# One-core attention and expert layer: head products between the first projections, latents split by blocks, router work between query steps

## The chip, the cores and the metric

The kernel runs on one core of a Trainium2 chip. The metric is device time in microseconds of one execution; less is better. Engines in this text: TensorE (PE, with its weight loads PEld), VectorE (DVE), ScalarE (ACT), GpSimd (POOL), and SyncE (SP), which here issues DMAs.

## What is computed

Four sequences of 512 tokens with 256 features are normalised; their attention and their expert layer are added to the input:

```python
x = L0_attn_h
xn = _layernorm(x, axis=-1)
x = x + _L0_attn_ref(xn, ...) + _L0_ffn_ref(xn, ...)
# attention
q_a = rms_norm(h @ w_q_a, g_q_a)                     # 256 -> 192
q = (q_a @ w_q_b)                                    # 16 heads of 128 + 64
kv_a = h @ w_kv_a                                    # 64 latent + 64 rotary
kv_nope = rms_norm(kv_a[..., :64], g_kv_a)
kv = kv_nope @ w_kv_b                                # per head 128 keys, 128 values
attn = softmax(causal((q_nope.k_nope + rope(q_pe).rope(k_pe)) * scale))
out = (attn @ v) @ w_o
# experts
logits = xf @ router_w.T
scores = softmax(logits); top 8 of 64, shares divided by their sum
# each expert takes its first 64 tokens: down(silu(gate(x)) * up(x)), weighted, added per token
```

## The kernel before

The 2048 tokens stand in 16 blocks of 128; a batch is four blocks. Each engine runs its own program, in the order in which it is written, and the engines meet at semaphores (`wait_ge`, `then_inc`). The order is written out by hand; no scheduler changes it. The parts that matter here:

- **First projections** (`first`, L1053 to L1068). x comes in four groups, is normalised by VectorE (`statistics`, `normalise`), transposed by TensorE (`x_t`, copied out by `xt_out`) and multiplied block by block with the joined weights of query latents (192), key latents (64), rotary keys (64) and router (64). ScalarE copies each block out of PSUM and sums its squares (`first_out`); VectorE takes the eight best router values and the latents' squares (L767 to L773).
- **Heads** (L1073 to L1113). Since keys and values come from one latent of 64, the weights of each head are joined once: `head_t` transposes four pieces of a head's weights, ScalarE copies them out (L582), `head_products` forms query times key weights and value times output weights. ScalarE writes the fp16 high part of each product, VectorE the rest (`values_out_low`, `combined_low`). Between heads ScalarE and VectorE do the work of the latents, all sixteen blocks in one go or in fours: root and reciprocal of the norms (L568, `rsqrt`), query latents split in two fp16 parts (`qa_high`, `qa_low`), rotary keys (POOL, L425 to L432), keys split (L601, L603, L824, L825), and the router's softmax, choice and shares (L819, L821, L835 to L841, POOL L437 and L441). Transposing DMAs on SP's queue bring the split latents and keys to their layout (`queries_across`, `keys_across`).
- **Query steps** (`queries`). 64 steps, one for each block and four heads: `project` (five 128x512 products on TensorE), `rotate` (VectorE, L860), `four_heads` (ScalarE, L624), `rope` (POOL, L476 and L478), `q_t` (TensorE, four transposes), `q_high` (ScalarE) and `q_low` (VectorE). Projections run three steps ahead, rotations two. Batches 0 and 3 are straight-line code, batches 1 and 2 a hardware loop with register addresses. Between the steps of the first three batches VectorE searches each expert's first 64 tokens in 18 half-rounds (`first_of_halves`); in the last batch eight more rounds (`first_of_all`), two DMAs and `row_numbers` follow.
- After step 63 come the attention over 256 units with the experts between them, and the output. The change doesn't touch this part.

## Time and profile before

| | us |
|---|---|
| median of 3 runs | 579.75 |
| lowest and highest | 579.53, 579.86 |
| the profiled execution's own time | 577.59 |
| its span | 575.7 |
| PE busy in the span | 530.1 |
| DVE busy | 415.0 |
| ACT busy | 350.6 |
| POOL busy | 325.6 |

The span begins with the first instruction and ends with the last. The profiled execution is 2.2 us shorter than the median of the timed runs, and 1.9 us longer than its span. Busy time of TensorE is modelled, since matmuls are pipelined. A duration on one line may cover several instructions (x4, x8), and consecutive instructions of one engine overlap a little.

### The profile page before, as it was taken

Reading aid. Unit: us, or ns where it says so; the run is one execution under the profiler, and the core shown is the slowest. Engines: PE = TensorE matmul, PEld = TensorE weight load, DVE = VectorE, ACT = ScalarE, POOL = GpSimd, SP = SyncE. Lnnn points to the kernel's source line nnn. Section 1 sums busy time; section 2 is a strip of 40 time slices with the busy share of each in tenths; the row PEclk is TensorE's granted clock in tenths of the full one; section 3 lists DMA queues with packets and bytes.
Section 4 is the critical chain, followed back from the end, with each engine's and each line's share of the span. In section 5 each row is a group of like instructions: output and inputs, shape, how many; then the busy total and the mean of one; then the engine's idle time right before and its main releaser. Section 6 shows DMA issues by size and latency. Waiting matters only on the chain.

```text
span 575.7 us, 12457 instructions
## 1 busy us (share of the span) xinstructions
PE 530.1 (92%) x4010; PEld 360.2 (63%) x4010; DVE 415.0 (72%) x1114; ACT 350.6 (61%) x1059; POOL 325.6 (57%) x461
## 2 busy tenths in 40 slices
PE   2979997998989879999999999999999999999895
PEld 1645553555555556667666677657776666777784
DVE  5657754989889777787878887878877888783111
ACT  2765633756566666777776777767777777773000
POOL 0023014888788844667655676556676555763653
PEclk9995557999999999999999999999999999999999
DMA  8997634000000130553433535234443434322774
GB/s 271 203 351 239 119 78 118 2 2 0 1 0 1 3 105 13 121 107 78 99 86 74 113 75 113 74 76 100 82 105 88 99 75 94 94 31 30 233 207 138
DMA packets 76009, 56.11 MB, mean 97 GB/s; under 512 B 28592, under 2 KB 74544, under 8 KB 75696
## 3 DMA queue, kind: packets, MB, share of 16 engines
q1 hardware_dynamic: 68816, 45.51, 29.2%
q0 software_dynamic: 6144, 9.44, 10.0%
q8 instruction: 32, 0.52, 0.4%
q10 hardware_dynamic: 992, 0.43, 0.3%
q14 instruction: 25, 0.20, 0.1%
HBM read 38.86 MB, written 13.34 MB: 91 GB/s over the span
## 4 chain that ended last, share of the span: by engine, by line
PE 46%; DVE 7%; POOL 7%; issue 5%; DMA 2%; ACT 1%; POOLq 0%; SPq 0%; DVEq 0%; ACTq 0%
PE psum L1177 13%; PE psum L1188 10%; PE psum L1156 5%; PE psum L1158 5%; PE psum L1157 5%; PE psum L1208 4%; DVE small L934 3%; POOL work L459 2%; POOL work L510 2%; PE psum L1218 2%; POOL work L512 1%; PE psum L1160 1%; PE psum L1201 1%; DVE queries L868 1%; DMA first_by_slot<-first_tokens 1%
## 5 line engine op out<-in xcount | busy, mean ns | idle before, releaser
L459 POOL TENSOR_SCALAR work<-work,small 128x32 f32<-128x32 f32 (+15 forms) x224 | 111.2, 505 | 113.3 <-DVE small L940 112.9
L651 ACT ACTIVATE work<-psum,small 128x512 f32<-128x512 f32 (+3 forms) x256 | 132.1, 526 | 11.7 <-DVE small L934 10.6
L934 DVE TENSOR_REDUCE small<-psum 128x2 f32<-128x832 f32 (+15 forms) x128 | 92.4, 722 | 36.0 <-PE psum L1160 33.7
L1177 PE MATMUL psum<-constants,work 128*128 128x128 f32 x640 | 96.3, 280 | 5.0 <-POOL work L459 3.7
L1177 PEld LDWEIGHTS psum<-constants,work 128*128 128x128 f32 x640 | 69.3, 141 | 33.3 <-issue 16.3
L1124 PE MATMUL psum<-work 128*128 128x512 f16 x320 | 81.6, 389 | 3.5 <-issue 3.5
L1188 PE MATMUL psum<-work,values 128*64 128x256 f32 x640 | 80.8, 381 | 2.5 <-DVE work L951 1.4
L659 ACT ACTIVATE work<-psum 128x512 f32<-128x512 f32 (+3 forms) x128 | 56.1, 438 | 35.2 <-PE psum L1177 34.9
L951 DVE COPY work<-psum 128x512 f32<-128x512 f32 (+3 forms) x128 | 62.0, 484 | 17.3 <-PE psum L1177 15.1
L1156 PE MATMUL psum<-keys_t,queries 128*128 128x448 f16 (+15 forms) x256 | 69.9, 279 | 1.4 <-DVE queries L868 1.4
L1158 PE MATMUL psum<-keys_t,queries 128*128 128x448 f16 (+15 forms) x256 | 69.9, 279 | 0.0
L1157 PE MATMUL psum<-keys_t,queries 128*128 128x448 f16 (+15 forms) x256 | 69.9, 279 | 0.0
L624 ACT ACTIVATE work<-psum 128x512 f32<-128x512 f32 x64 | 38.3, 599 | 41.7 <-DVE work L860 40.1
L1188 PEld LDWEIGHTS psum<-work,values 128*64 128x64 f32 x640 | 44.9, 137 | 26.8 <-DVE work L951 9.7
L476 POOL TENSOR_TENSOR work<-work,constants 128x256 f32<-128x256 f32 x64 | 46.7, 729 | 25.3 <-ACT work L624 25.2
L466 POOL DMA_INDIRECT moe_sums<-work,indices x32 | 51.7, 1614 | 8.7 <-issue 5.7
L868 DVE TENSOR_TENSOR queries<-psum,queries 128x512 f16<-128x512 f32 (+1 forms) x64 | 43.7, 683 | 12.2 <-ACT queries L629 12.1
L651 ACT ACTIVATION_READ_ACCUMULATOR work<-psum,small 128x1 f32 x256 | 52.1, 203 | 0.0
L1124 PEld LDWEIGHTS psum<-work 128*128 128x128 f16 (+1 forms) x320 | 31.8, 100 | 30.4 <-issue 7.8
L478 POOL TENSOR_TENSOR work<-work 128x256 f32<-128x256 f32 x64 | 46.5, 727 | 5.0
L1160 PE MATMUL psum<-causal_mask,identity_bf 128*128 128x32 bf16 (+3 forms) x256 | 49.3, 199 | 0.0
L1131 PE MATMUL psum<-constants,work 128*128 128x128 f32 x256 | 39.4, 276 | 8.8 <-POOL work L478 8.6
(140 smaller groups left out, 932.4 us busy)
## 6 DMA issues: line engine op xcount, KB each, us to landing
work<-in_L_ffn_w_gate_dram SPq DMA_DIRECT2D x32, 192.0 KB, 3.1
work<-in_L_ffn_w_up_dram SPq DMA_DIRECT2D x32, 192.0 KB, 3.7
work<-in_L_ffn_w_down_dram SPq DMA_DIRECT2D x32, 192.0 KB, 3.9
moe_sums<-queries SPq DMA_DIRECT2D x1, 4224.0 KB, 16.8
work<-moe_sums SPq DMA_DIRECT2D x32, 128.0 KB, 2.4
queries<-in_L_attn_h_dram SPq DMA_DIRECT2D x4, 512.0 KB, 9.1
queries<-in_L_attn_w_o_dram SPq DMA_DIRECT2D x1, 2048.0 KB, 28.9
token_rows<-work SPq DMA_DIRECT2D x1, 2048.0 KB, 21.6
```

Source lines behind the costliest of these rows:

```text
L459: pool.tensor_scalar(x, x, rinv[:, g % 4, s:s + 1], 1.0, ALU.mult, ALU.mult).then_inc(s_nrm[s], 1)
L651: ins = act.activation(PR[g % 4][:, s, 0:n], bank[:, 2 * (g % 2) + s, 0:n], ACT.Exp, bias=nmax[:, g % 4, s:s + 1], accum_out=sums[:, g % 4 ...
L659: act.activation(PT[:, c, 1, 0:n], bank[:, 5, 0:n], ACT.Copy).then_inc(s_pte[1], 1)
L934: dve.tensor_reduce(nmax[:, g % 4, :], bank[:, x:x + 2, 0:keys(t)], AX.X, ALU.max, negate=True)\
L951: dve.tensor_copy(PT[:, c, 0, 0:n], bank[:, 4, 0:n]).then_inc(s_pte[0], 1)
L1124: ins = pe.matmul(bank[:, n, :], x, w[c], start=(k == 0), stop=(k == 4))
L1156: pe.matmul(o[:, 0:nk], q[0], k[0], start=True, stop=False)
L1157: pe.matmul(o[:, 0:nk], q[0], k[1], start=False, stop=False)
L1158: pe.matmul(o[:, 0:nk], q[1], k[0], start=False, stop=True)
L1160: ins = pe.matmul(o[:, nk - QT:n], identb[:, :], maskb[:, 0:n - nk + QT], start=False, stop=True, skip_group_check=True)
L1177: ins = pe.transpose(bank[:, 4 + s, k * P:(k + 1) * P], PR[g % 4][:, s, k * P:(k + 1) * P], ident)
L1188: ins = pe.matmul(bank[64 * s:64 * s + 64, 6, 0:2 * P], V[:, b * QB + k, :], PT[:, :, s, k * P:(k + 1) * P], start=(k == 0), stop=(k == bl ...
```

## The change

The heads move into the loop of the first projections: from block 1 on, each block is followed by one head's transposes and the products of the head before it (two heads behind blocks 7 and 13), by the table `HEADS_BEFORE`. The weights come in halves of eight heads, with the last two x groups between them. The key scale `g_kv_a` goes into the heads' weights: VectorE scales the key columns of eight heads at a time (`key_weights`), and ScalarE and VectorE scale the value products. The copied transposes (`WT`) lie in the space of the keys, and all products pass through banks 6 and 7. Norms, latents and key rotations are done for a batch of four blocks as soon as its blocks are there, and each latent split is two blocks a step. The key splits' low parts go from VectorE to POOL. What belongs to the last batch, and the router's exponentials, sums and shares, goes between the query steps. The steps are straight-line code for all four batches, in the order of batches 1, 2, 0, 3, and the 18 half-rounds of the search lie between steps 8 and 46.

```diff
@@ constants @@
+QORDER = (1, 2, 0, 3)
+HEADS_BEFORE = [0, 0, 1, 2, 3, 4, 5, 6, 8, 9, 10, 11, 12, 13, 15, NH, NH]
+def place(i):
+    return QORDER[i // 16], i % 16
...
@@ tiles @@
-        WT = [x_sb.rearrange("p j n -> p (j n)")[:, 3 * NB * E + 320 * n:3 * NB * E + 320 * n + 320] for n in range(2)]
+        WT = [KT[:, n, :].bitcast(F32)[:, 0:320] for n in range(2)]
...
@@ SyncE @@
+            load_x(0)
+            sp.dma_start(cst[:, :], consts[:, 0:C_MASK]).then_inc(s_cst, 16)
+            sp.dma_start(late_c, consts[:, C_MASK:C_W]).then_inc(s_cst, 16)
+            load_x(1)
+            load_heads(0)
+            load_out(0)
+            load_x(2)
+            load_heads(1)
+            load_x(3)
+            load_out(1)
...
-            queries_across(0)
-            keys_across(0, s_khi)
-            keys_across(1, s_klo)
-            for g in range(1, QB):
+            for g in (0, 1, 2):
                 queries_across(g)
-            sp.wait_ge(s_rowsw, 1)
-            sp.dma_start(rows_v[:, :, R_WT:R_W], ROWS[:, :, R_WT:R_W]).then_inc(s_rowsd, 16)
+            sp.wait_ge(s_vo, NH)
+            for g in (0, 1, 2):
+                keys_across(g)
+            queries_across(3)
+            keys_across(3)
...
@@ GpSimd @@
+            def token_keys(n):
+                pool.wait_ge(s_sel, n + 1)
+                pool.tensor_tensor(SELK[:, :, n, :], SELK[:, :, n, :], cst[:, C_KEY + 8 * n:C_KEY + 8 * n + 8].unsqueeze(2)
                                    .broadcast_to([P, 8, E]), ALU.mult).then_inc(s_selk, 1)
+            for g in range(3):
+                for part in range(4):
+                    key_rope(g, part)
+                if g > 0:
+                    for part in range(2):
+                        key_low(g - 1, part)
+                if g == 2:
+                    token_keys(0)
...
+            for i in range(4 * NB):
+                if i == 4:
+                    token_keys(1)
+                if i in (6, 8, 10, 12):
+                    key_rope(3, i // 2 - 3)
+                if i in (14, 16):
+                    key_low(2, i // 2 - 7)
+                if i in (20, 22):
...
@@ ScalarE @@
+            for j in range(NB):
+                g = j // 4 - 1
+                if j in (4, 8):
+                    root(j // 4 + 1)
+                if j in (2, 6, 10):
+                    xt_out(j // 4 + 1)
+                first_out(j)
+                for hd in heads_at(j):
+                    wt_out(hd)
+                    if hd > 0:
+                        heads_high(hd - 1)
+                if j == 14:
+                    heads_high(NH - 1)
+                if j % 4 == 0 and g >= 0:
+                    scale_root(g)
+                if j % 4 >= 2 and g >= 0:
+                    qa_high(2 * j - 12 - 4 * g)
+                    qa_high(2 * j - 11 - 4 * g)
+                if j in (9, 13):
+                    keys_high(j // 4 - 2)
+                if j in (5, 7):
+                    rope_high(j // 6)
...
+                    if i == 4:
+                        scale_root(3)
+                    if i == 6:
+                        keys_by_expert()
+                    if i == 10:
+                        keys_high(2)
+                    if 2 <= i < 18:
+                        shares_exp(i - 2)
+                    if i in (9, 11, 13, 15):
+                        qa_high(i // 2 + 8)
+                    if i == 17:
+                        keys_high(3)
+                    if 21 <= i < 29:
+                        shares_out(2 * i - 42)
+                        shares_out(2 * i - 41)
+                    if i == 4 * NB - 1:
...
@@ VectorE @@
+            def key_weights(h):
+                a = slice(8 * h, 8 * h + 8)
+                dve.wait_ge(s_whead[h], 48)
+                dve.tensor_scalar(WKV[0:RK, a, 0:NOPE], WKV[0:RK, a, 0:NOPE], gk[0:RK, :], None, ALU.mult).then_inc(s_wk, 1)
...
+            def scales(g):
+                a = slice(4 * g, 4 * g + 4)
+                dve.wait_ge(s_rsd, g + 1)
+                rsqrt(rr[:, :, a], rsd[:, :, a], rv[:, :, a], rt[:, :, a]).then_inc(s_rr, 1)
+                dve.wait_ge(s_rr, g + 1)
+                for j in range(4 * g, 4 * g + 4):
+                    dve.tensor_scalar(V[:, j, :], AL[:, j, A_KV:A_PE], rr[:, 1, j:j + 1], None, ALU.mult).then_inc(s_v, 1)
...
+            def heads_low(hd):
+                if hd % 2 == 1:
+                    n = hd // 2
+                    dve.wait_ge(s_hivo, n + 1)
+                    low_scaled(WVO[:, 1, n, :], bank[:, 6, 0:H], gk, WVO[:, 0, n, :]).then_inc(s_lovo, 1)
+                if hd % 4 == 3:
+                    r = hd // 4
+                    a = slice(8 * (r // 2) + r % 2, 8 * (r // 2) + 8, 2)
+                    dve.wait_ge(s_hic, 2 * r + 2)
+                    low_scaled(heads(WC0[:, 1, :])[:, a, 0:64], heads(bank[:, 7, 0:256], 4), gs[:, 0:1],
+                               heads(WC0[:, 0, :])[:, a, 0:64]).then_inc(s_loc, 1)
+                    low_scaled(heads(WC1)[64:P, a, 0:64], heads(bank[0:64, 7, 256:512], 4), gs[0:64, 1:2],
+                               heads(WC1)[0:64, a, 0:64]).then_inc(s_loc, 1)
...
+            key_weights(0)
             for j in range(NB):
+                g = j // 4 - 1
+                if j % 4 == 0 and g >= 0:
+                    variances(g)
+                if j in (2, 6):
+                    statistics(j // 4 + 2)
+                for hd in heads_at(j):
+                    if hd > 0:
+                        heads_low(hd - 1)
+                if j in (4, 8):
+                    normalise(j // 4 + 1)
+                router_max(j)
+                if j == 14:
+                    heads_low(NH - 1)
+                if j % 4 == 1 and g >= 0:
+                    scales(g)
+                if j % 4 == 2 and g >= 0:
+                    without_best(g)
+                if j == 4:
+                    key_weights(1)
+                if g >= 0 and j % 4 >= 2:
+                    qa_low(2 * j - 12 - 4 * g)
+                    qa_low(2 * j - 11 - 4 * g)
+                if j == 11:
+                    chosen(0)
+                if j in (7, 9):
+                    rope_low(j // 8)
...
+                    if i == 0:
+                        without_best(3)
+                        below_max(0)
+                        below_max(1)
+                    if i == 1:
+                        chosen(1)
+                    if i == 3:
+                        variances(3)
+                    if i == 5:
+                        scales(3)
+                    if i in (12, 14, 16, 18):
+                        qa_low(i // 2 + 6)
+                    if 18 <= i < 21:
+                        expert_shares(i - 18)
+                    if i == 8:
+                        dve.wait_ge(s_key, 2)
+                    n = (i - 8) * 18 // 39
+                    if 8 <= i < 47 and n != (i - 9) * 18 // 39:
+                        first_of_halves(n // 2, n % 2)
...
@@ TensorE @@
+                if hd % 8 == 0:
+                    pe.wait_ge(s_wk, hd // 8 + 1)
+                w, n, k = WT[hd % 2], hd // 2, hd % 4
+                if k == 0:
+                    after(pe, s_loc, hd // 2)
+                pe.matmul(bank[:, 7, k * 64:(k + 1) * 64], w[:, 0:P], w[:, RQ:256], start=True, stop=True)
+                ins = pe.matmul(bank[0:64, 7, 256 + k * 64:320 + k * 64], w[:, P:RQ], w[:, RQ:256], start=True, stop=True)
+                if k == 3:
                     ins.then_inc(s_cmb, 1)
-                if n >= 2 and hd % 2 == 0:
-                    pe.wait_ge(s_lovo, n - 1)
+                if hd % 2 == 0:
+                    after(pe, s_lovo, n)
                 r = 64 * (hd % 2)
-                pe.matmul(bank[r:r + 64, n % 2, 0:H], w[:, 256:320], WO[:, x, :], start=True, stop=True)\
...
+            for j in range(NB):
+                if j in (2, 6, 10):
+                    x_t(j // 4 + 1)
+                first(j)
+                for hd in heads_at(j):
+                    head_t(hd)
+                    if hd > 0:
+                        head_products(hd - 1)
+                if j == 14:
```

How rows move, on TensorE in the first stage. Before, four blocks' products (L1058, two a block) stand between transposes of x (L1050), and the heads (from L1078) follow behind all of them:

```order
L1058 MATMUL psum<-queries 128x384 x8
L1050 MATMUL psum<-constants,work 128x128 x8
L1058 MATMUL psum<-queries 128x384 x8
L1050 MATMUL psum<-constants,work 128x128 x8
L1058 MATMUL psum<-queries 128x384 x12
L1078 MATMUL psum<-constants,queries 128x128
L1079 MATMUL psum<-constants,queries 128x64
L1080 MATMUL psum<-constants,queries 128x64
L1081 MATMUL psum<-constants,queries 128x64
```

Now, from the transposes of the second x group on, rows of blocks and heads alternate (L1216 a block, L1227 to L1230 a head's transposes, L1241 to L1249 the products of the head before):

```order
L1208 MATMUL psum<-constants,work 128x128 x8
L1216 MATMUL psum<-queries 128x384 x2
L1227 MATMUL psum<-constants,queries 128x128
L1228 MATMUL psum<-constants,queries 128x64
L1229 MATMUL psum<-constants,queries 128x64
L1230 MATMUL psum<-constants,queries 128x64
L1241 MATMUL psum<-keys_t 128x64
L1242 MATMUL psum<-keys_t 64x64
L1249 MATMUL psum<-queries,keys_t 64x256
L1216 MATMUL psum<-queries 128x384 x2
```

The head's seven rows stand between two blocks.

On ScalarE at the query steps. Before, the last head's copies (L582 to L616) are followed by steps of two rows, L624 (`four_heads`) and L629 (`q_high`):

```order
L582 ACTIVATE queries<-psum 128x320
L586 ACTIVATE w_values_out<-psum 128x256
L614 ACTIVATE work<-psum,queries 128x8x64
L616 ACTIVATE work<-psum,queries 64x8x64
L624 ACTIVATE work<-psum 128x512 x3
L629 ACTIVATE queries<-psum 128x4x4x32
```

Now (L697 and L702 are the same two), exponentials of one block (L713) stand in every step from step 2, and the root of the last batch (L641) in step 4, each behind a table load where the function changes:

```order
L697 ACTIVATE work<-psum 128x512
L713 ACT_TABLE_LOAD
L713 ACTIVATE queries<-queries 128x64
L702 ACTIVATE queries<-psum 128x4x4x32
L697 ACTIVATE work<-psum 128x512
L713 ACTIVATE queries<-queries 128x64
L702 ACTIVATE queries<-psum 128x4x4x32
L697 ACTIVATE work<-psum 128x512
L641 ACT_TABLE_LOAD
L641 ACTIVATE queries<-queries 128x2x4
L713 ACT_TABLE_LOAD
L713 ACTIVATE queries<-queries 128x64
```

Three table loads lie within three steps, where the router's one stood between the heads.

On VectorE at the same place. Before, a step has L860 (`rotate`) and L868 (`q_low`), and every second or third step a piece of the search:

```order
L868 TENSOR_TENSOR queries<-psum,queries 128x4x4x32
L876 COPY small<-constants 1x1
L880 MATCH_REPLACE queries<-eight_keys,queries 128x1024
L881 COPY first_of_halves<-eight_keys 128x8
L860 TENSOR_TENSOR work<-psum,constants 128x256
```

Now (L1003 and L1011 are the same two), the last batch's reciprocal roots (L847 to L851) and latents (L901) stand in step 5:

```order
L1003 TENSOR_TENSOR work<-psum,constants 128x256
L1011 TENSOR_TENSOR queries<-psum,queries 128x4x4x32
L847 RECIPROCAL queries<-queries 128x2x4
L848 TENSOR_TENSOR queries<-queries 128x2x4
L849 TENSOR_TENSOR queries<-queries 128x2x4
L850 TENSOR_SCALAR queries<-queries 128x2x4
L851 TENSOR_TENSOR queries<-queries 128x2x4
L901 TENSOR_SCALAR values<-queries 128x64 x4
```

These rows stood ahead of the first step.

## Rows read from the trace of the kernel before

**Rows 1.** Busy us of PE, PEld, DVE, ACT, POOL by stage; granted clock, DMA share

```profile
13.00:43.00 30.00, 26.07 (x96) 16.15 (x96) 19.24 (x100) 20.49 (x75) 3.87 (x3) 1.00 1.05 284
...
43.00:97.00 54.00, 50.03 (x184) 26.82 (x185) 33.86 (x93) 26.53 (x55) 10.49 (x10) 0.53 0.60 149
...
97.00:121.60 24.60, 24.50 (x144) 14.44 (x142) 22.33 (x49) 16.79 (x31) 21.56 (x31) 1.00 0.01 1
```

**Rows 2.** TensorE alone, in stretches: busy us (instructions), granted clock, DMA share

```profile
43.00:44.00 1.00, 0.57 (x4) 0.89 1.08 386
...
95.00:96.00 1.00, 1.00 (x7) 1.00 0.80 222
...
197.00:201.00 4.00, 2.06 (x14) 1.00 0.01 4
```

**Rows 3.** Instructions in order of time, first stage: start, duration, engine, line

```profile
13.37 4.36 PE L1058 MATMUL psum<-queries 128*128 128x384 f32 x8 [1.41 <-ACT queries L546]
...
17.56 1.04 PE L1050 MATMUL psum<-constants,work 128*128 128x128 f32 x8
...
18.43 5.33 PE L1058 MATMUL psum<-queries 128*128 128x384 f32 x16
```

**Rows 4.** In order of time: heads at half clock, first query projections

```profile
47.65 0.48 PE L1078 MATMUL psum<-constants,queries 128*128 128x128 f32 x1
...
53.02 0.48 PE L1078 MATMUL psum<-constants,queries 128*128 128x128 f32 x1
...
89.77 7.03 PE L1124 MATMUL psum<-work 128*128 128x512 f16 x20 [3.46 <-issue]
```

**Rows 5.** TensorE, first transposes of query steps 0, 16 and 48

```profile
96.64 0.60 PE L1131 MATMUL psum<-constants,work 128*128 128x128 f32 x4
...
121.59 0.65 PE L1131 MATMUL psum<-constants,work 128*128 128x128 f32 x4
...
177.62 0.55 PE L1131 MATMUL psum<-constants,work 128*128 128x128 f32 x3 [0.76 <-POOL work L478]
```

**Rows 6.** VectorE's copy in the loop and its search; POOL's group over the query stage

```profile
129.14 0.59 DVE L881 COPY first_of_halves<-eight_keys 128x8 f32 x1
...
133.01 1.21 DVE L878 MAX8 eight_keys<-queries 128x8 f32<-128x1024 f32 x1
...
L476 POOL TENSOR_TENSOR work<-work,constants 128x256 f32<-128x256 f32 x62 | 45.2, 729 | 11.9 <-ACT work L624 11.8
```

**Rows 7.** Loads and stores: issue in order of time; landing times and durations by line

```profile
2.25 1.65 SPq L297 DMA_DIRECT2D queries<-in_L_attn_h_dram  x3
...
5.86 1.50 SPq L303 DMA_DIRECT2D queries<-in_L_attn_w_kv_b_dram  x1
...
DMA to landing us min/median/max: 4.5/9.1/11.2
...
DMA to landing us min/median/max: 25.0/25.0/25.0
...
9.99 0.43 DVE L730 BATCH_NORM_STATS2 queries<-queries 128x6 f32<-128x256 f32 x1
...
31.44 10.71 SPq L314 DMA_DIRECT2D token_rows<-work  x1
...
L328 SPq DMA_TRANSPOSE work<-queries x16: 1176/1244/2173, 55.5 to 84.7; - x16
```

**Rows 8.** The same reduction sixteen times, and the POOL product beside its last

```profile
L770 DVE CUSTOM_DVE_ANT_0 queries<-queries x16: 196/206/2255, 27.9 to 39.3; 128x64 f32<-128x64 f32 x16
...
39.13 2.34 POOL L426 TENSOR_TENSOR queries<-queries,constants 128x1024 f32<-128x1024 f32 x1 [38.01 <-ACT queries L551]
```

**Rows 9.** ScalarE's table load; from first rotation to the end of POOL's second operation

```profile
67.35 1.28 ACT L610 ACT_TABLE_LOAD   x1
...
92.17 0.42 DVE L860 TENSOR_TENSOR work<-psum,constants 128x256 f32<-128x256 f32 x1 [2.74 <-PE psum L1124]
...
94.19 0.72 POOL L478 TENSOR_TENSOR work<-work 128x256 f32<-128x256 f32 x1
```

485 lines of the change are left out of this document (236 added, 249 removed).

## The prediction

> **What bounds the kernel now.** I read the busy times by stage first [rows 1], then the granted clock around its two steps [rows 2], then single instructions in order of time. Three stages are touched: first projections (13 to 43 us), head products and latent splits (43 to 97), query steps (97 to 206). From 206 to the end at 575.7 nothing is rewritten, and I leave those 370 us as they are.
>
> In the first stage TensorE is the limit: the row of 13 to 43 has PE at 26.1 of 30 us, and the missing 3.9 are one hole at its end, where the heads' first product waits for ScalarE. One block costs 5.33 / 4 = 1.33 us at full clock [rows 3]. The hole has a second effect: in the microsecond behind it the granted clock falls from 2.4 GHz (mean 0.89 in 43 to 44) to 1.2, and it is 1.00 again in 95 to 96, after five microseconds of 512-column fp16 products [rows 2, 4]. So all sixteen heads run at half clock, 53.02 - 47.65 = 5.37 us for two, 2.69 each [rows 4]. PE is "busy" 50.0 of 54 us there, DVE 33.9, ACT 26.5 and POOL 10.5 [rows 1]: slow work on one engine while three are half idle.
>
> The query steps are balanced on PE and POOL. Between 96.64 and 121.59 sixteen steps take 24.95 us, 1.56 each; the next thirty-two take 56.03, 1.75 each [rows 5]. Same arithmetic: these two batches run in a loop with register addresses, and there the 8-key copy takes 0.59 us. POOL's two rotary operations of 0.73 us fill 1.46 of every step [rows 6].
>
> **Part 1: first projections and heads in one stage.** PE work at full clock: two blocks before any head end at 13.37 + 4.36 = 17.7 [rows 3]. Then the first head needs its half of the weights and VectorE's scaling of them. Statistics of the second x group start at 9.99 without waiting, so that group has landed. Today the last x group lands by about 3.4 + 11.2 = 14.6 and the three head loads by 5.86 + 25.0 = 30.9, 16.3 us for all three [rows 7]. Half of that is 8.1: 10 + 8.1 = 18 us. The scaling is a 1024-column operation; DVE's search of that width takes 1.21 us [rows 6], so about 19.3. PE is idle for some 2 us.
>
> After that: 14 blocks x 1.33 = 18.6; three sets of eight transposes at 1.04 = 3.1 [rows 3]; sixteen heads at half of 2.69 = 21.5. Sum 43.3, end at 63. That halving is an estimate: the transposes and products are array time, but between them stand semaphore latencies that don't halve. The bounds are 1.35 and 1.6 per head (+4 us).
>
> The others fit beside it. ACT was busy 20.5 + 26.5 us in both stages [rows 1]; it keeps about 41, the last batch's splits, the exponentials and the key copy leaving it, and starts at 16: 57. DVE was busy 19.2 + 33.9; without 5 us that were waits for POOL [rows 8], about 8 us of router work and latent splits that go behind, and 2.4 us of key splits that go to POOL, it has some 37 left, of which 34 behind the weights: 56. With all three so close, in-order queues make them wait for each other. I walked them block by block with these durations: PE waits for DVE's two low parts before it may rewrite bank 7 at every fourth head (about 1 us, four times), and for the normalising of the last x group, which now stands behind head and latent work in DVE's row (1.7 us). I add 6 us: projection of query step 0 at 69, between 66 (nothing waits) and 74. Today it starts at 89.8 [rows 4].
>
> POOL's key rotations, cut into sets of four blocks, now lie beside DVE work. The trace shows what that can do: a DVE reduction with two SBUF operands has a median of 0.21 us, and the one that met POOL's 2.34 us product took 2.26 [rows 8]. POOL has about 11 us of such work in the stage (three sets of 2.2, four splits of 0.73, one 1.22). If half of it blocks DVE, DVE ends at 61 instead of 56, still under PE's 63: covered, but without reserve; that is the 74.
>
> From the first projection to the first transpose of step 0 it was 96.64 - 89.77 = 6.9 us at half clock [rows 4, 5]. At full clock it is about 1.2 us of products, then rotate, copy and two POOL operations, 2.75 us (92.17 to 94.91) [rows 9], plus 1 us because DVE still has latents to split: 5. So 69 + 5 = **74 instead of 96.6: -22.6 us**.
>
> The SP queue is moved too. The rows of the last x group are ready near 48 instead of before 31.4 [rows 7], and behind them transposing DMAs of 1.24 us go out. The batch that comes first now is batch 1, ten transposes behind: with 2 us for the store's issue and 1.3 for each, 51 + 13 = 64, under 69. What covers it is 5 us thick. If the row store takes the 10.7 us of issue that it took beside the zero fill, they land at 75 and the steps start 5 us later.
>
> **Part 2: query steps.** Today the first 48 take 177.62 - 96.64 = 81.0 us [rows 5]. The floor is 1.51 x 48 = 72.5 (an estimate: POOL's 1.46 and its two issue gaps; the straight-line batch, waits included, has 1.56). Added:
> - POOL, the engine with no slack: one key operation of 1.22, one set of rotations 2.2, four splits of 0.73: 6.3 us, all on the path.
> - The eighteen half-searches (1.2 us on DVE each) are squeezed into 39 steps. In the straight-line batch six of them cost 24.95 - 24.2 = 0.13 us each, in the looped ones 28.0 - 24.2 = 0.64 each. All steps are straight-line code now; being denser, I take 0.25: 4.5 us, between 2.3 and 11.5.
> - ACT: exponentials start at step 2, a root stands at step 4, exponentials again: three table loads of 1.28 us in place of one [rows 9]. ACT uses 1.2 of 1.5 us a step, so most is absorbed; 1 us is not.
> - DVE 8 us of router and latent work, 0.58 us of slack a step over 20 steps: covered unless it waits for POOL.
>
> 72.5 + 6.3 + 4.5 + 1 = 84: **+3 us**, between -2 and +15. The last sixteen steps keep their chain: eight search rounds, two DMAs, row numbers. No change.
>
> The Trainium skill, "ScalarE: Activation LUTs", section on what ACT_TABLE_LOAD costs, puts about 2.66 us on each switch, a drain included. The trace has 1.28 for the load and no row of a drain [rows 9]; by the page two more switches would be 5.3 us instead of 2.6, and the sum would be up to 2.7 us longer.
>
> **Sum.** The profiled execution took 577.6 us, 2.2 less than the median of 579.75. 577.6 - 22.6 + 3 = 558.0; on the median's scale 560.
>
> **Rivals.**
> B, the clock: the merged stage runs at 1.2 GHz. For it: heads alone never brought the clock back in 51 us though PE was busy. Against it: half the merged stage is 384-column products, beside which the clock rose at the start (its first eight matmuls took 4.36 us, the next sixteen 5.33 [rows 3]) and stayed; and once up it stays up when PE is busy only 2.06 of 4 us [rows 2]. What took it away was four idle microseconds; the wait for weights is 2, and 4 if the loads come late. Price: each us of full-clock work costs one more. The whole stage: 43.3, and 2 more in the three projections, gives 603; it decides against the change from 19.6 / 43.3 = 45% of the stage on.
> The Trainium skill, "TensorE: Matmul & The Clock Gate", section on PE-mode transpose, says that transposes don't count towards the raised clock. Four of a head's seven instructions are transposes, as are the x transposes; by that rule B gains weight, and its time is the 603 above.
> C, the clock is lost in the wait for weights and comes back within the stage: a quarter to a half of it, +11 to +22, 571 to 582.
> D, the query steps clog: each half-search costs 0.64 (11.5 us), and half of DVE's 8 us is exposed because it meets POOL's lock: 72.5 + 11.5 + 6.3 + 1 + 4 = 95, +15 instead of +3: 572. For it: [rows 8] and DVE at 22.3 of 24.6 us [rows 1]. Against: these operations are few, one every other step.
> That the change does not do what it says would be C with late weights: the heads wait for DMA instead of hiding.
>
> **Chances.** Forecast 0.60 (its own range 552 to 570), D 0.14, C 0.15, B 0.11. C lies faster by a third, about the same 0.03, the rest slower. Faster by over 0.2% (what a measurement of this kernel can tell from none): 0.60 + 0.14 + 0.05 = 0.79; within 0.03; slower 0.18. The range 550 to 582 leaves out B and a little on both sides.
>
> **What would show it.** First product of the query projections near 69, and PE's clock at 1.00 from 17 us on; two blocks and two heads in about 6 us between 20 and 60. Idle time of PE in that stretch put down to DVE's low parts or to ACT. 48 steps in 84 us, with long steps at 4 to 22 where POOL has its extra operations. I am wrong if the clock row shows fives between 20 and 70, if head weights land after 21, or if the steps average over 1.85.

## The result, and the profile after

The changed kernel takes 575.69 us in the median (574.08 to 576.82, 6 runs), the kernel before beside it 579.09 us (578.03 to 579.86). The ratio is 0.994, with a 95% interval of 0.9926 to 0.9955: faster by 0.6%, or 3.4 us. I had forecast 19.6 us less. The sign held, and so did the outer range of 550 to 582 us; the forecast's own range of 552 to 570 and its size did not.

The profiled execution took 574.5 + 1.75 us (span and what lies around it). The stages of the changed kernel, as in [rows 1] of the one before (stretch, its length, then busy us of each engine, the granted clock in PEclk, the DMA share and GB/s):

```profile
core 0: us, PE busy (x) PEld busy (x) DVE busy (x) ACT busy (x) POOL busy (x), PEclk, DMA share, GB/s
13.00:40.00 27.00, 26.10 (x120) 15.23 (x120) 16.93 (x82) 17.67 (x56) 4.14 (x8) 1.00 1.06 305
40.00:56.00 16.00, 11.97 (x43) 6.87 (x43) 11.64 (x40) 7.53 (x22) 1.75 (x3) 0.79 0.42 145
56.00:80.00 24.00, 21.84 (x107) 11.30 (x105) 17.50 (x75) 17.13 (x52) 6.51 (x10) 1.00 0.45 106
80.00:97.00 17.00, 10.72 (x63) 6.44 (x64) 10.05 (x27) 12.64 (x26) 12.97 (x19) 0.98 0.21 44
97.00:128.00 31.00, 25.97 (x140) 14.81 (x141) 25.82 (x49) 21.33 (x60) 24.03 (x34) 0.96 0.15 31
128.00:176.00 48.00, 43.02 (x239) 23.41 (x237) 43.46 (x97) 32.76 (x72) 38.49 (x54) 1.00 0.15 39
```

TensorE has its full clock nearly everywhere: the half clock that the heads had before (0.53 in 43 to 97, [rows 1]) is gone but for 40 to 56. Yet in the first 17 us of the query steps PE is busy only 10.7. The transposes of steps 0, 16, 32, 48 and 63, five rows from the timeline of PE (start, duration, line, operation; in brackets the idle time before it and what ended it), answer to [rows 5]:

```profile
80.06 0.65 PE L1292 MATMUL psum<-constants,work 128*128 128x128 f32 x4 [0.51 <-POOL work L532]
...
115.75 0.44 PE L1292 MATMUL psum<-constants,work 128*128 128x128 f32 x2 [0.54 <-POOL work L532]
...
149.22 0.49 PE L1292 MATMUL psum<-constants,work 128*128 128x128 f32 x3
...
176.29 0.55 PE L1292 MATMUL psum<-constants,work 128*128 128x128 f32 x3 [0.23 <-POOL work L532]
...
202.29 0.55 PE L1292 MATMUL psum<-constants,work 128*128 128x128 f32 x3 [1.25 <-POOL work L532]
```

Set side by side:

| | before | forecast | after |
|---|---|---|---|
| first transpose of step 0 | 96.64 | 74 | 80.06 |
| 48 steps, 0 to 48 | 80.98 | 84 | 96.23 |
| of them 0-16, 16-32, 32-48 | 24.95, 27.97, 28.06 | | 35.69, 33.47, 27.07 |
| step 48 to the last | 26.20 | 26.2 | 26.00 |
| last transpose to the end of the span | 371.9 | no change | 372.2 |

The first part gains 16.6 us. Steps 0 to 32 give back 16.2, steps 32 to 48 gain 1.0, and with the last two rows the sum is the 1.2 us by which the spans differ. (These are two single executions, 577.59 and 576.25 us; the medians are 3.4 us apart.)

### Where the 15 us stand

The timeline of all engines around steps 4 to 7 of the changed kernel shows the largest hole, some rows of DVE, ACT and PE:

```profile
88.33 1.28 ACT L641 ACT_TABLE_LOAD   x1
...
89.62 0.21 ACT L641 ACTIVATE queries<-queries 128x8 f32<-128x8 f32 x1
89.85 1.28 ACT L713 ACT_TABLE_LOAD   x1
...
90.26 0.73 POOL L532 TENSOR_TENSOR work<-work 128x256 f32<-128x256 f32 x1
...
92.70 0.19 DVE L847 RECIPROCAL queries<-queries 128x8 f32<-128x8 f32 x1
92.93 0.44 DVE L848 TENSOR_TENSOR queries<-queries 128x8 f32<-128x8 f32 x1
...
94.63 0.74 DVE L901 TENSOR_SCALAR values<-queries 128x64 f32<-128x64 f32 x4
95.29 0.42 DVE L1003 TENSOR_TENSOR work<-psum,constants 128x256 f32<-128x256 f32 x1
...
96.23 1.08 ACT L709 ACTIVATE queries<-psum 128x512 f32<-128x512 f32 x2
...
96.88 1.11 PE L1292 MATMUL psum<-constants,work 128*128 128x128 f32 x4 [5.37 <-ACT queries L709]
```

ScalarE loads the table for the root, then again for the exponentials; then VectorE works through the last batch's scales (L847 to L901) before the next rotation (L1003). TensorE waits 5.37 us. What it waits for is ScalarE's copy of the transposed token keys (L709, `keys_by_expert`): in ScalarE's program that copy stands behind `four_heads` of step 8, which waits for the rotation at 95.29. Step 6's own rotary rows had been ready since 90.99 (POOL, L532). Behind the wait the transposes take 1.11 us instead of 0.65: the granted clock is 0.50 in 97 to 99 and mixed (0.67) in 99 to 100. The second kind of hole is at steps 20 and 21, VectorE first and then ScalarE, which waits for it:

```profile
122.23 2.34 DVE L984 SCALAR_TENSOR_TENSOR queries<-queries 128x512 f32<-128x512 f32 x2
124.61 0.42 DVE L1003 TENSOR_TENSOR work<-psum,constants 128x256 f32<-128x256 f32 x1
124.95 0.68 DVE L1011 TENSOR_TENSOR queries<-psum,queries 128x512 f16<-128x512 f32 x1
125.55 1.21 DVE L988 TENSOR_REDUCE queries<-queries 128x16 f32<-128x1024 f32 x1
...
125.06 0.60 ACT L697 ACTIVATE work<-psum 128x512 f32<-128x512 f32 x1 [2.74 <-DVE work L1003]
```

The next rotation stands behind 2.3 us of the experts' shares, so ScalarE's copy of four heads waits 2.74 us, POOL waits for that, TensorE for POOL. With these rows I had several causes at once: table loads, exponentials, shares, searches, POOL's extra operations. The experiments price them one by one.

### The profile page after: what moved, and what is told of

Its sections match the earlier page's. It is cut to its first block, busy times and chain, and to the rows that moved or that the text cites. A ratio compares the mean times of both kernels' runs of the same rounds, so it can differ in the third digit from the quotient of the medians.

```text
span 574.5 us, 12282 instructions
## 1 busy us (share of the span) xinstructions
PE 518.1 (90%) x4010; PEld 352.4 (61%) x4010; DVE 415.6 (72%) x1141; ACT 361.8 (63%) x1122; POOL 332.0 (58%) x480
## 4 chain that ended last, share of the span: by engine, by line
PE 52%; DVE 17%; issue 11%; POOL 8%; ACT 6%; DMA 4%; SPq 1%; POOLq 0%; DVEq 0%; ACTq 0%
PE psum L1346 13%; PE psum L1357 10%; PE psum L1325 5%; PE psum L1327 5%; PE psum L1326 5%; PE psum L1377 4%; DVE small L1094 3%; PE psum L1216 3%; POOL work L513 2%; DMA queries<-in_L_attn_w_kv_b_dram 2%; ACT queries L702 2%; POOL work L569 2%; DVE work L1003 2%; POOL work L571 2%; PE psum L1387 2%
## 5 line engine op out<-in xcount | busy, mean ns | idle before, releaser
L1346 PEld LDWEIGHTS psum<-constants,work 128*128 128x128 f32 x640 | 69.3, 141 | 33.2 <-issue 16.4
L1285 PE MATMUL psum<-work 128*128 128x512 f16 x320 | 80.0, 382 | 1.2 <-ACT queries L611 1.2
L697 ACT ACTIVATE work<-psum 128x512 f32<-128x512 f32 x64 | 38.2, 598 | 34.0 <-DVE work L1003 33.6
L1011 DVE TENSOR_TENSOR queries<-psum,queries 128x512 f16<-128x512 f32 x64 | 43.7, 682 | 19.0 <-ACT queries L702 18.9
L1292 PEld LDWEIGHTS psum<-constants,work 128*128 128x128 f32 x256 | 29.0, 142 | 41.1 <-POOL work L532 32.1
L532 POOL TENSOR_TENSOR work<-work 128x256 f32<-128x256 f32 x64 | 47.2, 737 | 5.0
```

Source lines behind the costliest of these rows:

```text
L1285: ins = pe.matmul(bank[:, n, :], x, w[c], start=(k == 0), stop=(k == 4))
L1292: ins = pe.transpose(bank[:, 4 + m % 4, k * P:(k + 1) * P], QR[m % 4][:, k, :], ident)
L1346: ins = pe.transpose(bank[:, 4 + s, k * P:(k + 1) * P], PR[g % 4][:, s, k * P:(k + 1) * P], ident)
```

## The experiments

Totals are medians of runs on the device beside the kernel before in the same series (578.8 to 579.9). The stages are compared by their own lengths, from each profile: q is the start of the first transpose, S the time from step 0 to step 48. Both come from one execution of each kernel, and the same code does not give the same length each time. The kernels that share the changed kernel's first stage (e4 and e9 aside, which have more ahead of the steps) have q between 77.29 and 80.94. The four that share e1's query steps (e1, e6, e12, e13) have S of 92.75, 94.04, 92.86 and 94.77: steps 8 to 48 of it agree within 0.9 us, and the rest goes with whether the granted clock falls behind the hole at step 6. So a difference in q under 3.7 us, or in S under 2 us, counts here only where single steps show it.

| kernel | median | ratio to before (95%) | q | S |
|---|---|---|---|---|
| changed | 575.69 | 0.994 (0.9926-0.9955) | 80.06 | 96.23 |
| e1_root_first | 572.94 | 0.9901 (0.9869-0.9933) | 79.31 | 92.75 |
| e2_short_search | 567.38 | 0.9804 (0.9772-0.9836) | 78.91 | 87.40 |
| e3_no_shares | 567.07 | 0.9791 (0.9757-0.9825) | 79.37 | 86.26 |
| e4_last_before | 583.11 | 1.0074 (1.0049-1.0098) | 98.56 | 82.36 |
| e5_one_exp | 573.98 | 0.9924 (0.9902-0.9946) | 77.38 | 94.40 |
| e6_earlier_x | 574.62 | 0.9927 (0.9902-0.9952) | 83.41 | 94.04 |
| e7_short_pool | 572.35 | 0.9894 (0.9878-0.9911) | 77.29 | 91.44 |
| e8_both | 574.93 | 0.9946 (0.9926-0.9966) | 79.60 | 94.11 |
| e9_floor | 577.35, one execution | | 98.96 | 76.76 |
| e10_no_scaling | 570.94 | 0.9844 (0.9818-0.9871) | 80.94 | 90.88 |
| e11_spread | 568.75 | 0.9814 (0.9783-0.9844) | 79.30 | 89.69 |
| e12_rows_first | 570.84 | 0.9844 (0.9817-0.9871) | 78.15 | 92.86 |
| e13_no_wait | 572.93 | 0.9877 (0.9837-0.9917) | 77.53 | 94.77 |
| e14_no_copy | 567.88 | 0.9806 (0.9781-0.9831) | 78.16 | 87.56 |
| e15_all | 565.81 | 0.976 (0.9739-0.9781) | 76.80 | 87.55 |
| e16_dealt_out | 561.92 | 0.9704 (0.9687-0.9721) | 73.09 | 87.56 |

### The query steps: what each added piece costs

**One table load instead of three.**

```diff
 ScalarE, in queries():
-                    if i == 4:
+                    if i == 0:
                         scale_root(3)
 VectorE, in queries():
                     if i == 0:
+                        variances(3)
                         without_best(3)
...
-                    if i == 3:
-                        variances(3)
```

> The changed kernel with the last batch's variances and square root put ahead of the exponentials, so that ScalarE loads its tables once instead of three times in the query steps. Theory A (the two extra loads of 1.28 us set the hole behind step 5, and with it the half clock that follows): the gap of 7.9 us between the transposes of steps 5 and 6 shrinks to 4 or 5, the total falls by 3 to 5 us. Rival (the hole comes from VectorE's seven small scale operations in front of the next rotate and from the key copies): the total falls by less than 1 us, the loads were absorbed.

The total falls by about 2.8 us (the two intervals just overlap), S by 3.5. Of that, 2.1 us are the hole, steps 5 to 6 in 5.8 us instead of 7.9, and 1.35 the step behind it, which has its full clock here. That second part is not the loads' alone: e6 and e13 have e1's query steps, and their clock falls behind the same hole of 5.83 us (windows of e1, then of e13):

```profile
88.00:102.00 14.00, 10.73 (x68) 7.06 (x67) 10.75 (x23) 9.49 (x27) 10.87 (x18) 1.00 0.01 2
88.00:102.00 14.00, 10.72 (x51) 6.50 (x50) 9.14 (x19) 7.95 (x22) 9.00 (x14) 0.76 0.00 1
```

What is left of the hole, from e1's timeline of DVE, POOL and PE:

```profile
88.53 0.19 DVE L847 RECIPROCAL queries<-queries 128x8 f32<-128x8 f32 x1
88.68 0.72 POOL L530 TENSOR_TENSOR work<-work,constants 128x256 f32<-128x256 f32 x1
88.76 0.66 DVE L848 TENSOR_TENSOR queries<-queries 128x8 f32<-128x8 f32 x1
89.46 0.17 DVE L849 TENSOR_TENSOR queries<-queries 128x8 f32<-128x8 f32 x1
89.48 0.74 POOL L532 TENSOR_TENSOR work<-work 128x256 f32<-128x256 f32 x1
89.66 0.59 DVE L850 TENSOR_SCALAR queries<-queries 128x8 f32<-128x8 f32 x1
...
90.97 1.52 DVE L901 TENSOR_SCALAR values<-queries 128x64 f32<-128x64 f32 x4
...
93.99 0.66 PE L1291 MATMUL psum<-constants,work 128*128 128x128 f32 x4 [3.27 <-ACT queries L709]
```

The scales take 3.9 us (88.53 to 92.41). Operations of eight columns take 0.17 us, and 0.59 to 0.66 where they begin while POOL's rotary operation of 0.72 us runs: the same slowing as in [rows 8], now on small operations. Both theories had a part: without the two loads the hole is 2.1 us shorter, and the scales, with the key copy (L709) that stands behind them in ScalarE's row, are what is left.

**The searches, cut short.** In `first_of_halves`, `KEYT` becomes `KEYT[:, 0:64]` in the search and in the removal.

> The changed kernel with each half-search over 64 of the 1024 keys; the rest of the keys is left out of the search, so other tokens are chosen and no output is comparable. It prices the eighteen 1.2 us operations on VectorE between steps 8 and 46. As I predicted them (0.25 us each): -4.5 us. Clogging (0.64 us each and more, since ScalarE's exponentials and VectorE's moved work stand around them): -10 to -15 us, and steps 12 to 32 near 1.6 us each.

S falls by 8.8 us, 0.49 us for each of eighteen half-searches. Steps 24 to 48 now all stand 1.51 or 1.52 us apart.

**The router's shares, left out.**

> The changed kernel without the experts' shares: the 16 exponentials, the three VectorE steps that normalise them and the 16 scalings are left out (the first choice flags are stored in their place). If ScalarE's added 0.55 us a step are what makes the steps long: -8 to -12 us, steps 0 to 16 in 27 us instead of 35.7. If the searches are what holds (rival): -4 us, only the table loads and the 3.5 us of VectorE's shares go.

S falls by 10.0 us, the 3.5 of e1 in it (without exponentials the steps have no table load at all), so 6.5 us for the shares. Of these 6.5, steps 0 to 16, where the exponentials stand, have 0.4 (31.83 against e1's 32.22), steps 16 to 32 the rest. I took this as a mark against the exponentials and tried them by themselves; VectorE then also subtracts the maxima in one operation of 1024 columns at step 2:

```diff
-                    if 2 <= i < 18:
-                        shares_exp(i - 2)
+                    if i == 4:
+                        act.wait_ge(s_nm, 1)
+                        act.activation(EX, EX, ACT.Exp).then_inc(s_ex, 1)
```

> As e1_root_first, and the sixteen exponentials of one block each are one of 1024 columns again, as in the kernel before (there 1.06 us); VectorE subtracts the maxima in one operation, and the negligible 1e-20 of the full sum is left out. Theory S (ScalarE's sixteen exponentials with their accumulator reads, 0.55 us each, filled its last slack): 5 us less than e1, about 568, steps 2 to 16 near 1.55 us. Rival V (VectorE's shares and splits between steps 12 and 24 set the pace, ScalarE only waits for them): 1 us less at most, since VectorE's work stays the same in sum.

Theory S fell. S is 94.40, 1.6 us more than e1's. Steps 2 to 4 are 0.8 us longer, and that is VectorE's new subtraction, ahead of the table load (84.84) and the exponential of 1.06 us (86.13):

```profile
80.90 1.50 DVE L1065 TENSOR_TENSOR queries<-queries 128x1024 f32<-128x1024 f32 x1
```

Steps 6 to 7 take 2.9 us at the lower clock (1.6 in e1, but 2.4 and 3.0 in e6 and e13), and steps 12 to 24 went from 26.5 to 25.4 us only. The sixteen small ones, some 0.55 us each beside 1.2 us of copies, had nearly been absorbed. ScalarE was not the limit.

**Only the scalings left out.**

> e1_root_first without the sixteen scalings of the shares on ScalarE (two in each of steps 21 to 28; they are left out, the unscaled shares are stored). Together with e3_no_shares and e5_one_exp it divides the 6.5 us of the router work. If ScalarE's two scalings a step (0.6 + 0.6 + 0.6 us against 1.51) are the cause: steps 24 to 32 in 13.2 us instead of 15.0 and some 4 us in all. If VectorE's normalising at steps 18 to 20 is (2.3 + 1.2 us): under 2 us.

S is 90.88, 1.9 us less than e1's, all of it in steps 24 to 32 (13.2 instead of 15.0 us). So of the shares' 6.5 us the scalings are 1.9, and by subtraction VectorE's normalising with what it delays is most of the other 4.6; no run leaves it out alone. The mechanism was right for its 2 us, the 4 us in all were not there.

**POOL's extra operations, narrowed.** Last key rotation and last token keys over 4 of 64 columns, beside e1.

> As e1_root_first, with GpSimd's last key rotation and second product of token keys narrowed to 4 of 64 columns; the rest of both is left out. It prices 3.4 us of the 6.3 us that I put on the path for GpSimd. As I predicted (GpSimd has no slack): 2.5 to 3.4 us less than e1. Rival (GpSimd waits in these steps for ScalarE and VectorE and has room): under 1 us.

S falls by 1.3 us where 3.4 us of work were taken away, and the two places are those of the narrowed operations: step 3 to 4 takes 1.55 us instead of 2.34, step 5 to 6 5.38 instead of 5.83. POOL waits for ScalarE in these steps and has room for about two thirds of the work. The total (572.35 against 572.94) can't tell it from nothing.

**Part 2 undone.** The last batch's scales, latents and keys, and all shares, ahead of step 0 again:

> The changed kernel with its second part undone: the last batch's scales, latents and keys and all router work stand ahead of the first query step again; heads and first projections stay merged. If the query steps were lengthened by that work: first transpose at 92 to 98 instead of 80, 48 steps in 80 to 85 us instead of 96, total within 3 us of the changed kernel. Rival (the denser search and the straight-line order alone make them long): steps still 90 us or more, total 585 or more.

S is 82.36 us, inside the 80 to 85 expected before the run, with only the searches beside the steps, but q is 98.6 instead of 80: ahead of the steps the same work costs 18.5 us, between them 13.9. TensorE does nothing from 80 to 98 there, and its granted clock is 0.50 in that stretch. The total is 7.4 us longer than the changed kernel's. So dealing this work between the steps is worth 7 us as it was dealt, and part 1 with all of it in front of the steps is slower than the kernel before by 0.7%. Two of my own numbers were off here: q by half a microsecond beyond its band, the total by 4 us.

**The floor.** e4 with the short search:

> e4_last_before with the short search of e2_short_search (64 of 1024 keys; the rest of the search is left out): query steps with nothing beside them. It measures the floor that I had put at 1.51 x 48 = 72.5 us. By that sum the 48 steps take 72 to 75 us, and the eighteen full half-searches cost the rest of e4's 82.4 us, 0.4 to 0.5 each. Rival (the half clock and the waits at the start of the row are part of it): 77 us or more.

The transposes of steps 8 and 48, from e9's timeline of PE, and the busy times between:

```profile
115.09 0.38 PE L1283 MATMUL psum<-constants,work 128*128 128x128 f32 x2
...
175.72 0.49 PE L1283 MATMUL psum<-constants,work 128*128 128x128 f32 x3
```

```profile
115.00:175.00 60.00, 60.00 (x359) 38.00 (x358) 46.80 (x134) 43.21 (x80) 55.95 (x80) 1.00 0.00 1
```

Forty steps take 60.63 us, 1.516 each: the floor of 1.51 was right. The rest of S = 76.76 is the start, 98.96 to 115.09, at first with the lower clock; so S lies just under the rival's 77. The eighteen full half-searches of e4 cost 5.6 us, 0.31 each, where I expected 0.4 to 0.5. And VectorE is busy 46.8 of 60 us in it, 1.18 us a step even with its searches cut to 64 keys: it has 0.33 us a step to give away, 16 us in 48 steps. Into these the change puts 18 half-searches of 1.2 us (21.6 us) and some 8 us more. In the changed kernel's 128 to 176 (first block of rows) DVE is busy 43.5 of 48, and in e4, with nothing but the searches beside the steps, 56.3 of the 60 us from 115.

**The same work dealt out.** e5 with the scales at step 7 behind the copy of the keys, the shares' product in two steps, one scaling a step from 14 to 29. On ScalarE the copy of the keys moves as well, ahead of `four_heads` of step 8:

```diff
 ScalarE, in queries():
+                    if i == 6:
+                        keys_by_expert()
                     if i + 2 < 4 * NB:
                         four_heads(i + 2, (i + 2) % 16)
...
-                    if i == 6:
-                        keys_by_expert()
...
 VectorE, in queries():
-                    if i == 5:
+                    if i == 7:
                         scales(3)
-                    if 18 <= i < 21:
-                        expert_shares(i - 18)
+                    if i in (9, 10, 12, 13):
+                        expert_shares((9, 10, 12, 13).index(i))
...
 ScalarE, in queries():
-                    if 21 <= i < 29:
-                        shares_out(2 * i - 42)
-                        shares_out(2 * i - 41)
+                    if 14 <= i < 30:
+                        shares_out(i - 14)
```

> e5_one_exp (one root load, one exponential) with the added work dealt out so that no step holds more than one long extra piece: the last batch's scales at step 7 behind the copy of the keys instead of step 5 ahead of it, the two halves of the shares' product at steps 9 and 10, the sum at 12, one scaling a step from 14 to 29. If it is VectorE's bursts in front of the next rotation that make the holes (3.9 us of scales between 88.5 and 92.4, 2.3 + 1.2 us of shares around 122): the hole at step 6 shrinks from 5.8 to 3 us, 4 to 6 us in all, total 567 to 570. Rival (VectorE's row is full, so its work costs its length wherever it stands): 1 us at most, 572.

568.75, 5.2 us under e5, and S 4.7 us less with the same operations. Step 5 to 6 is 2.8 us (5.99 in e5), as expected: it now holds only the eight transposes and copies of the keys. But steps 8 to 12, where the shares now stand, take 9.7 us instead of 6.4, so these 3.2 us came back. The 4.7 us are 1.3 at step 6 to 7, which has its full clock here, and 3.6 in steps 16 to 32, where the shares had stood in one piece and the scalings in pairs, less 0.2 behind. So order counts; and S is still 89.7, far over the floor, with DVE busy 71.5 of the 76 us from 93 to 169. The two theories are both partly true: order gave 4.7 us, and what is left goes with a VectorE that is nearly never idle. Which of the moves gave how much was not tested one by one; the hole at step 6 had two causes, the scales and the place of the key copy, and both were moved at once.

**Nine copies fewer on VectorE.**

```diff
-                    dve.max(EIGHT[:, :], KEYT).then_inc(s_tk, 1)
+                    dve.max(KM[:, n * 8:n * 8 + 8], KEYT).then_inc(s_tk, 1)
...
-                    dve.tensor_copy(KM[:, n * 8:n * 8 + 8], EIGHT[:, :]).then_inc(s_tk, 1)
```

> e11_spread, and the search writes its eight keys straight to their place, so that nine copies of 8 columns (0.15 to 0.68 us each on VectorE, with their issue) go. If VectorE's row is full between steps 8 and 46: 2.5 to 4 us less than e11, 565 to 566. Rival (only long pieces in front of a rotation cost, small ones are absorbed): under 1 us.

S falls by 2.1 us for nine copies of eight columns, 0.24 us each (87.56, 87.55 and 87.56 in e14, e15 and e16), and the total by 0.9, a difference that the two intervals do not tell from none; by the total, the rival's "under 1 us" is what came. In S even small pieces on VectorE cost about their length, which speaks for the full row, with less than I expected.

### The first stage: two waits and the clock

In the changed kernel q is 80.06 where I had 74. Its timeline of PE around 41 and 52 us:

```profile
41.53 1.04 PE L1249 MATMUL psum<-queries,keys_t 128*64 128x256 f32 x2 [1.61 <-DVE w_values_out L923]
42.50 2.81 PE L1216 MATMUL psum<-queries 128*128 128x384 f32 x4
...
52.21 1.97 PE L1208 MATMUL psum<-constants,work 128*128 128x128 f32 x8 [2.02 <-DVE work L858]
53.97 2.12 PE L1216 MATMUL psum<-queries 128*128 128x384 f32 x4
```

Two waits for VectorE, and behind each a block of 2.8 or 2.1 us instead of 1.56.

Whether the clock falls behind the first of them is not the same each time. In e14, whose first stage is the changed kernel's, the wait is there and the clock stays at 1.00 until 49:

```profile
41.45 0.65 PE L1244 MATMUL psum<-queries,keys_t 128*64 128x256 f32 x2 [1.60 <-DVE w_values_out L923]
40.00:49.00 9.00, 6.54 (x30) 3.45 (x30) 6.81 (x20) 6.25 (x20) 1.03 (x3) 1.00 0.45 158
```

The same in e9 and e10. And in e4, e5 and e7 the second wait is missing although nothing was done about it: their clock was at its lower level long enough behind the first one for VectorE to catch up.

**Both of VectorE's x steps earlier** (`statistics` of the last group at block 3, `normalise` ahead of the head work):

> As e1_root_first, with the statistics of the last group of x at block 3 instead of 6, and its normalising ahead of VectorE's head work at block 8 instead of behind it. If the first stage lies 5 us behind my forecast because VectorE's row makes TensorE wait twice (1.6 us for the low parts, 2.0 us for the normalised rows) and the granted clock is 1.2 GHz after both: first transpose 3 to 5 us earlier (75 instead of 79.3), total as much less. Rival (the pitch of a block with a head, 2.9 instead of 2.7 us, is the whole delay; a wait removed comes back at the next bank): less than 1 us.

Slower at q: 83.4, in an execution of 579.35 us, the slowest of e6's five (e8, with the same first stage, has q at 79.60). The statistics waited for the transfer of the last x group, which stands behind the second half of the weights in the queue (e6's waits; columns: us in total, times, longest):

```profile
DVE queries L837 <- DMA queries<-in_L_attn_h_dram: 11.1, 2, 7.0
```

Behind that wait stood the low parts, and TensorE waited 6.4 us. The median, 574.62, is no better than e1's 572.94. It tells nothing of my theory, only that the group lands at 33.5 there.

> e5_one_exp and e6_earlier_x together. If the causes are apart, the savings add up: 563 to 566 us with theory S and the two waits of the first stage, 570 to 572 if neither holds.

574.93, above both expected ranges: e5 and e6 had no saving to add, and the sum shows none.

**Only the normalising earlier.**

> e1_root_first with the last x group normalised ahead of VectorE's head work at block 8, and its statistics left at block 6, where the group has landed (e6_earlier_x waited 7 us for it at block 3). If VectorE's order in the first stage is what delays TensorE there: TensorE's wait of 2.0 us before the last x transposes goes and with it the half clock behind it, first transpose 2 to 3 us earlier, 570. Rival (the wait moves to the heads' low parts): within 1 us of e1.

The wait at 52 is gone and q is 78.15, inside the 77.29 to 80.94 of the unchanged first stage, so q alone shows no gain; and by e4, e5 and e7 the wait can also go by itself. The clock is no better, as the windows of e12 show:

```profile
40.00:50.00 10.00, 9.04 (x21) 4.29 (x21) 7.22 (x26) 3.80 (x11) 0.00 (x0) 0.51 0.61 207
```

In this execution one wait of 1.61 us, from 39.35, is followed by ten microseconds at 1.2 GHz, through which PE worked without a gap.

**The other wait taken away** (the first two latent splits and the first marking behind the head work of block 7):

> e12_rows_first, and VectorE's marking of the best choices and first two latent splits stand behind its head work of block 7 instead of ahead of it, which is what TensorE waited 1.6 us for at 39.4. If that wait is what takes the clock: granted clock 1.00 from 20 to 70 us, first transpose at 73 to 75 instead of 78.2, total 3 to 5 us under e12 (566 to 568). Rival (the clock falls for another reason, such as the mix of small products): clock still near 0.5 to 0.8 between 40 and 50, within 1.6 us of e12.

Neither came true. There is no wait at 39.4 and the clock is 1.00 from 40 to 50; but q is 77.53 and the total 572.93, 2.1 us over e12's, and the clock is lower (0.66 in 50 to 55) behind a new wait. From e13's timeline of PE:

```profile
45.46 0.22 PE L1234 MATMUL psum<-constants,queries 64*128 64x64 f32 x1
48.51 0.41 PE L1245 MATMUL psum<-keys_t 128*128 128x64 f32 x2 [2.82 <-DVE work L923]
```

VectorE was busy 9.55 of the 10 us from 40 to 50 there and idle for 3.45 us before 55.5: the work had been moved, not dealt out. Of the total, 1.9 us are S, with e12's query steps and a clock of 0.76 in 88 to 102.

> e11_spread, e13_no_wait and e14_no_copy together: 560 to 563 us if the first stage keeps its clock and VectorE's row is the bound of the query steps; 567 if neither holds.

565.81, with e13's first stage (q 76.80) and e14's steps (87.55): better than either alone, 3 us short of the forecast, again with a wait of 2.82 us (at 47.7) and the lower clock behind it.

**Dealt out over the stage.**

```diff
+                if j == 9:
+                    for k in range(4):
+                        qa_low(k)
...
-                if j in (7, 9):
-                    rope_low(j // 8)
+                if j in (11, 12):
+                    rope_low(j - 11)
```

> e15_all with VectorE's first four latent splits and first marking at block 9 and its two weight splits of 1024 columns at blocks 11 and 12, where its row was idle for 3.4 us, so that only the variances and the normalising stand between its head work of blocks 7 and 8. If the two waits are the cause of the lost clock: granted clock 1.00 from 20 to 70, first transpose at 72 to 74 instead of 76.8, total 561 to 563. Rival (VectorE is as full as TensorE in this stage and the wait comes back somewhere): within 1.5 us of e15_all's 565.8.

The windows of e16 over the stage, and its first projection and first transpose in the query steps:

```profile
30.00:40.00 10.00, 10.00 (x58) 6.18 (x57) 8.38 (x37) 9.73 (x28) 2.28 (x4) 1.00 1.09 377
40.00:50.00 10.00, 9.53 (x51) 5.59 (x51) 8.61 (x40) 8.22 (x26) 1.30 (x2) 1.00 0.96 329
50.00:60.00 10.00, 8.90 (x43) 4.88 (x42) 9.87 (x32) 7.39 (x24) 2.91 (x4) 1.00 0.58 109
```

```profile
68.10 4.48 PE L1285 MATMUL psum<-work 128*128 128x512 f16 x20 [1.22 <-ACT queries L611]
...
73.09 0.66 PE L1292 MATMUL psum<-constants,work 128*128 128x128 f32 x4 [0.51 <-POOL work L532]
```

The clock is 1.00 throughout the stage, and the mean granted clock of all five executions is 0.994 to 0.997 (e15: 0.990 to 0.992). The longest single wait of TensorE for VectorE is 1.1 us, and the stage is 3.7 us shorter than e15's with the same operations. The five executions took 561.3 to 562.5 us, e15's five 564.8 to 565.8, so this gain does not hang on one profile. The total is 561.92 us: 3.0% under the kernel before, and 13.8 us under the changed one.

## Why the prediction was right in sign and wrong in size

Of the 18.3 us by which the profiled execution missed 558.0, 6.1 are the first part and 12.2 the 48 query steps.

**What bounds the kernel, part 1.** Right in the mechanism, 6 us too early. The clock of the heads came back, and q fell by 16.6 of the forecast 22.6 us. The weights were used at 18.04 and the first head began at 18.85 (forecast 18 and 19.3). One block with one head takes 2.87 us or a little more (first projections start at 20.37, 23.25 and 26.12) where my bounds gave 1.33 + 1.35 to 1.6: near the upper one. The first projection of step 0 came at 75.08 instead of 69, above the band of 66 to 74; its distance to q was 5.0, as forecast. The stage from its first head to that projection, in the changed kernel and in e16 (length, then busy us of PE, PEld, DVE, ACT, POOL, the granted clock):

```profile
18.85:75.08 56.23, 50.42 (x241) 29.04 (x242) 38.89 (x164) 37.86 (x117) 10.96 (x17) 0.94 0.68 203
18.21:68.10 49.89, 47.08 (x240) 27.27 (x241) 39.30 (x164) 37.98 (x118) 11.06 (x17) 1.00 0.79 234
```

TensorE's waits are 56.2 - 50.4 = 5.8 us: the "I add 6 us" was right. The term that failed is the 43.3 us of work. At full clock it is 47.1 (e16), 3.8 more than the sum with a head at half of 2.69 us gave; the other 3.3 are the clock, which I had let stand at 1.00 behind the waits: 0.79 over the 16 us from 40 to 56 is 6.7 us at half clock. In e16 the projection starts at 68.10, near my 69, but partly by luck: its waits are 2.8 us where I had 6, and its work is longer than mine by 3.8.

**The last x rows and SP.** The store went out at 52.18 (forecast near 48); the latents of batch 1 had landed by 72.4 (forecast 64), before the projection at 75.08. The first transpose's chain shows VectorE, ScalarE and POOL, no DMA. Covered, as I said, by 2.7 us where I had 5.

**Part 2, 84 us against 96.2.** By terms, with the runs' prices:

| term | forecast | measured | from |
|---|---|---|---|
| floor of 48 steps | 72.5 | 72.8 | e9: 1.516 x 48 |
| 18 half-searches | 4.5 (2.3-11.5) | 8.8 | changed minus e2 |
| table loads | 1 | 2.1 in the hole, 3.5 with the clock behind it | changed minus e1 |
| shares (VectorE and ScalarE) | 0, "covered" | 6.5 | e1 minus e3 |
| POOL's extra work | 6.3, all on the path | 1.3 for 3.4 of it | e1 minus e7 |

The searches by themselves, with nothing else moved into the steps, cost 82.36 - 76.76 = 5.6 us (e4 minus e9), 0.31 each against my 0.25. They cost 8.8 in the changed kernel; in steps 32 to 48 both prices are 2.8, the excess stands in steps 0 to 32, where the other work is. The terms do not simply add: 72.8 + 8.8 + 3.5 + 6.5 is 91.6. The other 4.6 us are not shown one by one: the last batch's scales, latents and keys are in them, the transposes of the keys (1.3), and the start of the row, where even e9 has 4.0 us over its floor (76.76 against 72.8). Only POOL's share (1.3 us) was priced alone.

The step that failed is "0.58 us of slack a step over 20 steps: covered" on VectorE. I had taken [rows 1] (22.3 of 24.6 us busy) as a sign for rival D and then counted VectorE's slack as if the searches weren't in its row. Against its own busy row of 1.18 us (e9) the slack is 0.33 us a step, and the searches alone want more: 21.6 us in 39 steps, 0.55 a step. What the runs showed in its place: the shares, put at nothing, cost 6.5 us, of which ScalarE's scalings are 1.9; nine copies of eight columns cost 2.1; and the place of the work in the row counts too, 4.7 us between e5 and e11 with the same operations.

POOL was sized the other way: I took it for the engine without slack and put its whole 6.3 us on the path; where it was priced it cost 1.3 of 3.4.

**The table loads.** I wrote that most is absorbed, 1 us is not. Without the two loads of 1.28 us the hole is 2.1 us shorter, and the step behind it 1.35 us, at the full clock; since the clock falls behind the same hole in e6 and e13, with one load, the price by S is between 1.5 and 3.5 us (changed against e13 and against e1). The load is 1.28 us in the changed kernel too, and the next row begins 0.01 us behind it (88.33 to 89.62): no time for a drain.

The Trainium skill, "ScalarE: Activation LUTs", section on what ACT_TABLE_LOAD costs, would have 5.3 us for two switches, drains included; the run gave 3.5, of which 2.1 are the hole and 1.35 the clock behind it.

**The rivals.** B and C (clock) were false for the stage as a whole, with 0.79 in 40 to 56 as the nearest thing: some 12% of the stage at half clock, where C had a quarter to a half, and not from the wait for weights. That much of a head is transposes did not keep the clock down: it is 1.00 in 13 to 40, with heads from 18.85 on, and in e16 over the whole stage. D (the steps clog, +15 us) is what happened: +15.3 us, though by another sum than mine (0.49 a search and not 0.64; shares 6.5 and not 4). On the profiled execution's scale D was 570; with the first transpose 6 us later than forecast that is 576, and the profiled execution took 576.25; that the two agree so closely is luck, since the terms do not. I gave D 0.14; its rows, DVE at 22.3 of 24.6 us, were in my own first group, and should have had more.

**What I said would show me wrong**, "if the steps average over 1.85": they averaged 2.00.
